# SyncE holds the first FFN weights and all later loads until the third own x tile has landed

### What is the reference?

```python
def _L0_attn_ref(hidden_states, Wq, Wk, Wv, Wo):
    qf = hidden_states @ Wq.T
    kf = hidden_states @ Wk.T
    head_f = jnp.ones((NUM_HEADS, RANK), hidden_states.dtype)
    scores = jnp.einsum('hr,bir,bjr->bhij', head_f, qf, kf)
    attn = jax.nn.softmax(scores.astype(jnp.float32), axis=-1)
    v = (hidden_states @ Wv.T).reshape(b, s, NUM_HEADS, HEAD_DIM).transpose(0, 2, 1, 3)
    out = jnp.einsum('bhij,bhjd->bhid', attn, v)
    return out.transpose(0, 2, 1, 3).reshape(b, s, HIDDEN) @ Wo.T
def _L0_ffn_ref(x, w_gate, w_up, w_down):
    gated = jax.nn.silu(x @ w_gate.T) * (x @ w_up.T)
    return gated @ w_down.T
xn = _layernorm(x, axis=-1)
s = _L0_attn_ref(xn, Wq, Wk, Wv, Wo)
g = _silu(_L0_ffn_ref(xn, w_gate, w_up, w_down))
x = x + s * g
```

### Which lines change?

SyncE waits for the semaphore of the third own x tile (`x_loaded[TT - 2]`, TT = 4) before it issues `gu(0)`. As it issues in program order, `wqk`, `down(0)`, `gu(1)`, the x block, and the `xt` blocks behind it are issued later as well. Nothing else is changed.

```diff
             sp.dma_start(fold_whole[:, KD - 1, WO], wvo[KD - 1, :, WO]).then_inc(wvo_loaded[KD - 1], 16)
             for i, half in enumerate(HALVES):
                 sp.dma_start(fold_whole[:, KD - 1, WV, half], wvo[KD - 1, :, WV, half]).then_inc(wv_last_loaded[i], 16)
+            sp.wait_ge(x_loaded[TT - 2], 16)
             load_gu(0)
             sp.dma_start(wqk_whole[:], wqk).then_inc(wqk_loaded, 16)
             load_down(0)
```

### Where does the old version spend its time?

How to read it: one execution, slowest core, us unless ns; L and a number is a source line. 1 busy time by engine, 2 the same in 40 slices (tenths; PEclk the granted TensorE clock), 3 DMA queues, 4 the chain that set the end, 5 groups by cost and what they waited for, 6 DMA issues and landing times.

```text
span 226.6 us, 3437 instructions; the slowest of 8 cores (225.2 to 226.6 us)
## 1 busy us (share of the span) xinstructions
PE 220.1 (97%) x986; PEld 181.9 (80%) x986; DVE 159.4 (70%) x297; ACT 113.9 (50%) x199; POOL 4.3 (2%) x20
## 2 busy tenths in 40 slices
PE   7699999999999999999999999999999999999994
PEld 7576888888888888888888888888888888888883
DVE  2485997986995957588986674988620899962255
ACT  4205887554664556563344288474316999302200
POOL 1000000000005000000000000000000000000000
PEclk9969999999999999999999999999999999999999
DMA  6999987795214030504404412422103900000013
GB/s 145 257 311 306 344 234 307 197 250 204 77 64 137 5 139 1 142 0 140 136 15 130 139 33 108 142 85 57 46 0 97 276 0 1 0 3 0 0 46 139
DMA packets 10193, 26.69 MB, mean 118 GB/s; under 512 B 960, under 2 KB 1984, under 8 KB 9536
## 3 DMA queue, kind: packets, MB, share of 16 engines
q1 hardware_dynamic: 9744, 25.17, 35.7%
q10 hardware_dynamic: 432, 1.31, 1.8%
HBM read 24.38 MB, written 2.10 MB: 117 GB/s over the span
## 4 chain that ended last, share of the span: by engine, by line
PE 94%; DMA 3%; DVE 0%; SPq 0%; ACT 0%; issue 0%; DVEq 0%; ACTq 0%
PE ps L347 43%; PE ps L475 19%; PE ps L521 19%; PE ps L380 3%; PE ps L426 3%; DMA fold_whole<-wvo 3%; PE ps L407 2%; PE ps L354 2%; PE ps L442 1%; PE ps L387 1%; SPq L276 0%; ACT fold_hi L568 0%; DVE g L945 0%; DVE x_res L948 0%; PE ps L395 0%
## 5 line engine op out<-in xcount | busy, mean ns | idle before, releaser
L475 PE MATMUL ps<-xt_own,gu_hi 128*128 128x512 f32 x128 | 39.5, 390 | 0.0
L347 PE MATMUL ps<-xt_own,gu_hi 128*128 128x512 f32 x120 | 36.9, 389 | 0.0
L707 DVE TENSOR_TENSOR gu_lo<-gu_whole,gu_hi 128x512 fp32r<-128x512 f32 x32 | 21.9, 687 | 13.1 <-ACT gu_hi L568 13.1
L475 PEld LDWEIGHTS ps<-xt_own,gu_hi 128*128 128x128 f32 x128 | 23.9, 188 | 5.0 <-issue 0.2
L568 ACT ACTIVATE gu_hi<-gu_whole 128x512 fp32r<-128x512 f32 x32 | 19.1, 624 | 14.9 <-DMA gu_whole<-wgu 14.9
L347 PEld LDWEIGHTS ps<-xt_own,gu_hi 128*128 128x128 f32 x120 | 22.5, 188 | 4.7
L475 PE MATMUL ps<-xt_own,gu_lo 128*128 128x512 f32 x64 | 24.9, 389 | 0.0
L347 PE MATMUL ps<-down_hi,gated_hi 128*128 128x512 f32 x64 | 24.9, 389 | 0.0
L347 PE MATMUL ps<-down_lo,gated_hi 128*128 128x512 f32 x64 | 24.9, 389 | 0.0
L347 PE MATMUL ps<-down_hi,gated_lo 128*128 128x512 f32 x64 | 24.9, 389 | 0.0
L521 PE MATMUL ps<-p_hi,xn_hi 128*128 128x512 f32 x64 | 24.9, 389 | 0.0
(11 more groups left out here) (127 smaller groups left out, 375.4 us busy)
## 6 DMA issues: line engine op xcount, KB each, us to landing
gu_whole<-wgu SPq DMA_DIRECT2D x16, 512.0 KB, 4.9
down_whole<-wdown SPq DMA_DIRECT2D x16, 256.0 KB, 3.3
xn_whole<-x SPq DMA_DIRECT2D x3, 1024.0 KB, 11.2
xr_whole<-xt SPq DMA_DIRECT2D x2, 1024.0 KB, 17.4
fold_whole<-wvo SPq DMA_DIRECT2D x2, 512.0 KB, 7.5
xn_whole<-x SPq DMA_DIRECT2D x4, 256.0 KB, 9.2
fold_scratch<-fold_out SPq DMA_DIRECT2D x1, 1024.0 KB, 6.2
xr_whole<-xt ACTq DMA_DIRECT2D x1, 1024.0 KB, 8.1
```

The source lines that it names most:

```text
L347: ins = mm(dst, stat(a), mov(b), start=(first and i == 0), stop=(last and i == 2))
L475: last = mm(ps[:, B_UP, :], (gu_hi, gu_lo)[a][c % 2][:, 1, k, :], xt_own[:, b, k, :], start=(k == 0 and i == 0), stop=(k == KD - 1 and i = ...
L707: return nc.vector.tensor_tensor(dst, whole, first.bitcast(F32), ALU.subtract)
```

### What were the times without the change?

| | before |
|---|---|
| time, median of 3 runs | 228.39 us (228.09 to 228.88) |
| the profiled execution's own time | 228.1 us |
| its span, slowest core (core 2) | 226.6 us (cores 225.2 to 226.6) |
| granted PE clock, core 2 / the others | 0.992 / 0.998 to 1.000 |
| PE busy | 220.1 us (97%) |
| DVE / ACT busy | 159.4 us (70%) / 113.9 us (50%) |
| PE's share of the chain that ended last | 94% (DMA 3%, the load of `wvo`) |
| first FFN weights issued by SyncE | at 7.59 us |
| DMA engines' busy share, 9 to 12, 12 to 14, 17 to 20 us | 1.00, 1.00, 1.01 |
| moved, 5 to 9, 9 to 12, 12 to 14, 14 to 17 us | 225, 284, 292, 326 GB/s |
| granted PE clock, 9 to 12, 12 to 14, 14 to 17 us | 0.89, 0.50, 0.87 |

### Did it help?

Slower: a run takes 0.53% more time than it did.

The changed kernel took 229.05 us (median of 22 runs) against 228.25 us for the kernel before (22 runs beside them); the ratio is 1.0053, with a 95% interval of 1.0037 to 1.0069. That is about 1.2 us slower, a small loss that is clear of the noise.

What follows compares the result with a forecast made beforehand. TensorE was taken to set the end almost alone from 9.93 us. With 0 gained and 0 to 0.3 us lost, the forecast was 228.5 us, range 227.3 to 230.1 us (chances 0.24 faster, 0.48 same, 0.28 slower).

Steps and rivals of the forecast that it cites:

- TensorE is the bound and that only a load which turns into its wait can cost: From 9.93 us TensorE sets the end almost alone; the change loses only if a later load becomes a TensorE wait.
- the hold ends at about 12.8 us: At SyncE, the third own x tile lands at about 12.8 us, so gu(0) is issued then instead of at 7.59 us.
- gu(0) takes some 5 us in a queue without backlog: In the DMA queue, some 5 us from gu(0)'s issue to landing, so about 18 us against about 17.4 us before.
- gu(0) may land up to 20.2 us for free: At ScalarE's split of gu(0), 18.70 us, a 1.50 us gap until 21.34 us makes landing up to 20.2 us free.
- the DMA engines idle about 1 us: In the DMA queue during the hold, about 1 us idle; everything behind gu(0) comes that much later.
- of the loads behind gu(0) only the xt block needs a price: ScalarE's first xt wait, at 28.53 us, grows from 0.99 to about 2 us; gated_lo has 1.9 us slack before TensorE.
- nearly nothing is gained: At the wvo load and x tiles, 0 gained: wvo has landed either way, and VectorE does not idle for x tiles.
- The strongest way to slower: Queue restart on all cores costs 3 us or more, TensorE stalls 1 to 2 us, its clock falls: 230.3 us.

### Why was the prediction right in its range and wrong in its sum?

Main cause: SyncE's hold at the third own x tile emptied the DMA queue. The mean rate between 14 and 17 us fell from 352 to 217 GB/s, gu(0), the first FFN weights, landed 1.3 us later and the next x block 1.9 us later on the mean core, 4.4 us on the slowest. TensorE then waited for both: at the first gate product of the FFN, which stands behind ScalarE's split of gu(0), and at the up product of chunk 1 (up(1)), which stands behind VectorE's statistics of the x block. In two traces of the change, first transpose to first gate took 0.3 and 0.9 us more than before on the mean core, and from the up product of chunk 0 (up(0)) to the first keys product 0.8 and 0.6 us more. Against that stands a gain: the first transpose started 0.3 to 0.4 us sooner. The sum is 0.7 and 1.2 us on the mean core; the time, which goes by the slowest core, rose by 1.2 us (ratio 1.0053). With gu(0) issued ahead of the same hold both waits were gone on all eight cores, and the span of the slowest core of a die was 226.8 us, as in the kernel before; with the change it was 228.4 us (7, 8 and 9 dies, all with a granted clock of 0.99 or more on their four cores).

The forecast was 228.5 us, 0 to 0.3 us lost, in a range of 227.3 to 230.1 us; measured were 229.05 us. The direction and the range held. The sum did not: it had neither of the two waits, and the range held only because it was wide enough for them.

- That TensorE is the bound and that only a load which turns into its wait can cost: right. The losses in the traces are such waits and the low clock behind them, and in the profiled executions of before and after the time from the keys to the end is 185.5 to 185.7 us on every core.
- That the hold ends at about 12.8 us and gu(0) takes some 5 us in a queue without backlog, so lands at 18 us: the second number was right (4.0 to 6.3 us, mean 5.3; in a second trace 4.1 to 6.9, mean 6.0), the first too early (13.0 to 14.5 us, mean 13.5). The landing was at 18.8 us on the mean core and at 20.1 us on the latest, in the second trace at 19.7 and 21.1 us.
- That gu(0) may land up to 20.2 us for free: this step failed, with a wait of 0.4 to 1.3 us at the first gate on two cores of one trace and six of the other. It was read on core 2, the slowest core before, whose transposes began at 19.7 us; of all cores it alone had run its fold at a low clock (0.50 in 12 to 14 us). The other cores began them at 18.3 to 19.1 us and so need gu(0) up to 1.4 us sooner; on core 0 a split of gu(0) that began at 19.58 us already cost 0.8 us at the first gate. The core with the longest span had the most slack at this load. ScalarE's order is what turned it into a wait: the copies of the transposed tiles, whose input was there, stood behind the split. The Trainium skill, "PSUM — Partial Sum Buffer", section "Engine vs sequencer instructions", says that the queues of ScalarE and VectorE are strictly first in, first out; the traces agree, as the copy starts at 20.63 us, at the split's end, though the transposes that it needs had started at 18.14 us and taken 1.91 us.
- That the DMA engines idle about 1 us and what lies behind gu(0) comes that much later: mis-sized, 1.9 us on the mean core for the x block and the xt block.
- That of the loads behind gu(0) only the xt block needs a price: this step failed too, by omission. The xt block did come late, and TensorE showed no wait for gated_hi, the high part of the gated product, as forecast. The next x block was left out of the sum. Before, it landed 0.9 to 2.6 us ahead of VectorE's statistics, and here too core 2 had the most; a block 1.9 us later on the mean core uses that up. With this one load late by 4.0 us and nothing held, the kernel took 231.93 us, ratio 1.0167. Left out as well were the FFN weights of chunk 2, which SyncE issues at 27.2 us on the mean core into the same backlog: they landed at 35.6 us against 33.2 us, and TensorE waited for what ScalarE and VectorE do behind their split, 0.2 to 0.4 us at the keys on two cores of either trace.
- That nearly nothing is gained: a little was. The first transposes began at 18.3 and 18.4 us on the mean core with the hold, against 18.7 us without, and the Wo part of the last wvo pair landed at 14.9 and 15.2 us against 15.3 us. Core 2, on which this was read, does not wait for that pair; on five other cores TensorE did before, 0.2 to 1.1 us, and with the hold on two in either trace, 0.3 to 0.7 us. The Trainium skill, "DMA: Bandwidth & Descriptors", section "Two DMAs through the same engine are not ordered", says that within one queue of one DMA engine descriptors start in order but are pipelined; that fits a small gain, as gu(0), issued behind that pair, would not start ahead of it. With 0.5 MB issued ahead of the hold the gain was gone (first transposes at 18.7 to 18.9 us on the mean core, the Wo part at 15.2 and 15.4 us). No run isolates it, and it is small beside the 1.1 to 1.9 us by which the cores of one trace differ; the kernel with only the statistics moved and no hold began its transposes at 18.5 us.
- The strongest way to slower was named as gu(0) later than 20.2 us or gated_lo, the low part of the gated product, later than its use, a stall of 1 to 2 us, then a low clock, 230.3 us. Its end came, a stall of 2.0 us and a granted clock of 0.79 in 32 to 40 us on the slowest core of the profiled execution (231.16 us), but over a load that it did not name: there gu(0) landed by 20.1 us on every core, TensorE never waited for gated_lo, and the 2.0 us were the x block's. The median, 229.05 us, stayed well below it.

Open: how the 1.2 us divides between the two main entries. The two traces of the change differ (0.3 and 0.8 us, 0.9 and 0.6 us on the mean core), and the ratios with one entry closed, 1.0040 each (the x block's statistics moved out of the way; the small loads put ahead of the hold), have intervals that reach the change's own.

### What carries over to other kernels?

A hold that lets an urgent load go first must leave enough bytes in front of it to keep the DMA engines busy until the next issue lands; here 0.5 MB ahead of the hold kept the rate, and only where it was the load needed first (gu(0)) were all waits gone. Read the slack of every load that moves, on every core: the slowest core may have the most slack at the very load in question, and the metric takes the worst core after the change. Look at what stands behind the waiting instruction in its engine's program: the loss came through ScalarE's copies and VectorE's product, which themselves needed nothing that was late.

### What did the runs show of the hardware?

- A short idle time of TensorE can cost about twice its length. With the next x block alone late, 3.34 us idle on one core were followed by a granted clock of 0.51 for 4 us, and the stage grew by 6.3 us. Of five other cores with 2.6 to 2.9 us idle, three kept a granted clock of 1.00 in 30 to 42 us and grew by 2.7 to 3.0 us, and two had 0.86 and grew by 4.3 and 4.7 us. In the change 2.00 us idle on core 0 were followed by 0.79 in 32 to 40 us. What tells the cases apart isn't settled by these runs.
- The DMA share is not the rate: in 20 to 26 us it was 0.97 to 1.02 before, at 330 to 361 GB/s, and 0.94 to 1.00 after, at 254 to 322 GB/s. Different loads were in flight in that stretch (before, much of the x and xt blocks); the cause was not tested.
